# Cross attention and a 16-expert feed-forward: tokens scattered to fixed regions per expert, group by group, and the shared expert divided before and behind the experts

**Profile.** The page is one execution under the profiler, slowest core; times in us unless marked ns, Lnnn a source line. Parts: engine busy times, 40 slices in busy tenths (PEclk is TensorE's granted clock), DMA queues, the critical chain, the costliest instruction groups (busy, mean ns, idle before and its releaser), DMA issues.

```text
span 295.2 us, 5910 instructions
## 1 busy us (share of the span) xinstructions
PE 261.3 (89%) x1652; PEld 230.9 (78%) x1653; DVE 184.4 (62%) x523; ACT 127.1 (43%) x337; POOL 137.9 (47%) x182
## 2 busy tenths in 40 slices
PE   0989999999999989899999995999999999997630
PEld 0968789899999967699999995687878787885630
DVE  0589797889898843599977663144445444442544
ACT  0164456554646444323332330265656555663300
POOL 9001059844453543003776774055555565565270
PEclk9999999999999999999999999599999999999975
DMA  6999990101010159900232332425454554432894
GB/s 209 390 380 335 319 25 21 36 19 36 18 36 20 37 166 330 394 38 18 92 110 76 108 109 95 123 89 165 146 161 143 152 173 145 160 126 89 268 405 182
DMA packets 33991, 43.83 MB, mean 148 GB/s; under 512 B 9041, under 2 KB 26962, under 8 KB 33970
## 3 DMA queue, kind: packets, MB, share of 16 engines
q1 hardware_dynamic: 30032, 32.62, 36.8%
q0 software_dynamic: 3792, 10.43, 9.5%
q10 hardware_dynamic: 146, 0.53, 0.6%
HBM read 22.69 MB, written 18.77 MB: 140 GB/s over the span
## 4 chain that ended last, share of the span: by engine, by line
PE 36%; POOL 16%; issue 16%; DMA 10%; POOLq 8%; DVE 7%; ACT 3%; SPq 1%; DVEq 0%; ACTq 0%
PE quad L724 13%; POOL tokens_by_expert L470 10%; PE result L736 7%; POOLq L400 4%; PE turned L718 4%; DMA we_sb<-results 3%; POOLq L402 3%; POOL probs L409 2%; DMA attn_w<-in_wk 2%; PE quad L630 2%; DMA expert_bufs<-tokens_by_expert 2%; PE quad L730 2%; POOL wsi_low L416 2%; DMA tokens_by_expert<-xn_all,pos 2%; DMA results<-expert_bufs 2%
## 5 line engine op out<-in xcount | busy, mean ns | idle before, releaser
L476 POOL DMA_INDIRECT results<-expert_bufs x47 | 45.1, 959 | 45.1 <-ACT expert_bufs L941 45.1
L724 PE MATMUL quad<-we_sb,expert_bufs 128*128 x188 | 50.4, 392 | 0.0
L409 POOL TENSOR_TENSOR probs<-probs,srec 128x616 f32<-128x616 f32 x16 | 19.4, 1215 | 55.0 <-DVE srec L1058 55.0
L1271 DVE SCALAR_TENSOR_TENSOR expert_bufs<-expert_bufs,quad 128x128 f32<-128x128 f32 x47 | 13.5, 287 | 45.8 <-ACT expert_bufs L933 45.8
L570 PE MATMUL result<-vo_sb,pt_sb 128*128 128x256 f32 (+3 forms) x160 | 37.3, 380 | 0.8 <-ACT pt_sb L836 0.8
L651 PE MATMUL quad<-x2t_high,wsi_high 128*128 128x256 f32 x128 | 36.5, 285 | 0.6 <-ACT expert_bufs L941 0.6
L470 POOL DMA_INDIRECT tokens_by_expert<-xn_all,pos x32 | 31.9, 996 | 9.9 <-issue 9.1
L651 PE MATMUL quad<-x2t_high,wsi_low 128*128 128x256 f32 x128 | 35.9, 280 | 0.0
L651 PE MATMUL quad<-low,wsi_high 128*128 128x256 f32 x128 | 35.7, 279 | 0.0
L724 PEld LDWEIGHTS quad<-we_sb,expert_bufs 128*128 128x128 f32 x188 | 33.1, 196 | 3.2 <-issue 0.4
L570 PEld LDWEIGHTS result<-vo_sb,pt_sb 128*128 128x128 f32 (+1 forms) x160 | 29.3, 190 | 4.6 <-ACT pt_sb L836 1.1
(11 more groups left out here) (164 smaller groups left out, 583.8 us busy)
## 6 DMA issues: line engine op xcount, KB each, us to landing
we_sb<-in_w_expert SPq DMA_DIRECT2D x4, 1536.0 KB, 9.3
expert_bufs<-tokens_by_expert SPq DMA_DIRECT2D x47, 130.0 KB, 2.2
tokens_by_expert<-filler SPq DMA_DIRECT2D x1, 6016.0 KB, 32.3
xn_all<-xn SPq DMA_DIRECT2D x16, 128.0 KB, 2.0
xn_all<-results SPq DMA_DIRECT2D x4, 512.0 KB, 7.8
we_sb<-results SPq DMA_DIRECT2D x4, 512.0 KB, 8.5
x_all<-in_x SPq DMA_DIRECT2D x3, 512.0 KB, 10.2
out_x<-x_all SPq DMA_DIRECT2D x3, 512.0 KB, 4.0
```

The costliest lines, as they stand in the source:

```text
L409: pool.tensor_tensor(p3, p3, srec[:, par, :].unsqueeze(2).to_broadcast([P, H, M]), ALU.mult).then_inc(S["probs_set"], 1)
L476: pool.indirect_dma_start(results_dram, bass.IndirectOffsetOnAxis(xs[:, t % XS_RING, D:D + 1].bitcast(U32), 0), ys[:, t % YS_RING, :], Non ...
L724: last = mm(quad[:, 0, par, 0:2 * P], xst[:, par, k, :], we_flat[:, bass.ds(off + k * 2 * P, 2 * P)], start=(k == 0), stop=(k == KD - 1))
L1271: v.scalar_tensor_tensor(ega[:, par, :], eth[:, par, :], 1.0, quad[:, 0, par, 0:P], ALU.add, ALU.mult).then_inc(S["ega_set"], 1)
```

**Starting point.**

| what | before |
|---|---|
| median of 3 runs (lowest, highest) | 298.34 us (296.83, 298.82) |
| profiled execution: its own time, its span | 296.9 us, 295.2 us |
| mean granted TensorE clock | 0.967 |
| TensorE busy (matmul) | 261.3 us, 89% |
| VectorE, ScalarE, GpSimd busy | 184.4, 127.1, 137.9 us |
| scatters of the tokens, GpSimd | 32, 996 ns each |
| results scattered, GpSimd | 47, 959 ns each |
| fill of the list in DRAM | 6016 KB, 32.3 us to landing |
| written to and read from HBM | 18.77 MB, 22.69 MB |

**Reference program.**

```python
x = x + attention(layernorm(x), ctx)      # 8 heads of 64, Wq, Wk, Wv, Wo, bo
xt = layernorm(x).reshape(-1, 256)
gates = softmax(xt @ Wg.T)                # 16 experts
scores, inds = top_k(gates, 2)
scores = scores / sum(scores)
g = einsum('td,ehd->teh', xt, We_gate)
u = einsum('td,ehd->teh', xt, We_up)
y_all = einsum('teh,edh->ted', silu(g) * u, We_down)
y = sum(take_along_axis(y_all, inds, 1) * scores)
shared = silu(xt @ Ws_gate.T) * (xt @ Ws_up.T) @ Ws_down.T   # 512 wide
out = x + y + sigmoid(xt @ Wsg.T) * shared
```

**Patch.** Every expert owns a region of 17 blocks of 128 rows in DRAM, with its first row known beforehand, so a group of four tiles can be scattered once its own ranks are known. The attention loop, now written out step by step, also makes logits, choice, ranks and positions of groups 0 to 2 (the last of these ends behind the loop), and issues 12 of the 32 scatters in its steps 10 to 15. The filled list is replaced by 31 constant blocks; 16 of them are copied, DRAM to DRAM, to the end of each expert's rows once the final counts are known, the others stand for unused tiles. Expert tiles are loaded from rows read from a table. First and second choices have their own copies of the rows. The first layer norm's application goes from VectorE to ScalarE, two of the small operations of the second one from GpSimd to VectorE. Four shared groups run before the experts and four behind them.

```diff
-    NG_FIRST = NG - 1
-    ADDED = T // G4 - 1
+    NG_FIRST = 4
...
-    xs_dram = nc.dram_tensor("tokens_by_expert", (ET * P, XW), F32, kind="Internal").ap()
-    results_dram = nc.dram_tensor("results", ((2 * T + ET) * P, D), F32, kind="Internal").ap()
-    LOOP0, LOOP1 = 4, T - 4
+    REGION = T * P + P
+    CONST0 = E * REGION
+    CONST_BLOCKS = 2 * E - 1
+    xs_dram = nc.dram_tensor("tokens_by_expert", (CONST0 + CONST_BLOCKS * P, XW), F32, kind="Internal").ap()
+    results_dram = nc.dram_tensor("results", ((2 * T + CONST_BLOCKS) * P, D), F32, kind="Internal").ap()
...
+        def second_rows(g):
+            return rows1 if g < 2 else rows0[:, (g - 2) * G4:(g - 1) * G4, :]
+        def second_rows_free(eng, g):
+            if g >= 1:
+                eng.wait_ge(scattered[0][1] if g == 1 else scattered[g - 2][0], 16 * G4)
...
+            const_rows = xs_dram[CONST0:, :].rearrange("(n p) d -> p n d", p=P)
+            sp.dma_start(const_rows[:, :, 0:D], filler[:, :].unsqueeze(1).to_broadcast([P, CONST_BLOCKS, D])).then_inc(S["rows_filled"], 16)
+            sp.dma_start(const_rows[:, :, D:XW], spare[:, :, :]).then_inc(S["rows_filled"], 16)
+            def copy_rows(g):
+                second_rows_free(sp, g)
+                for t in range(g * G4, (g + 1) * G4):
+                    sp.wait_ge(S["xn2_set"], t + 1)
+                    sp.dma_start(second_rows(g)[:, t % G4, 0:D], rows0[:, t, 0:D]).then_inc(copied[g], 16)
...
+            sp.wait_ge(S["pads_known"], 1)
+            for e in range(E):
+                row = sp.value_load(pad_row[0:1, e:e + 1], min_val=0, max_val=CONST0)
+                block_row = CONST0 + (E - 1 + e) * P
+                sp.dma_start(xs_dram[bass.ds(row, P), :], xs_dram[block_row:block_row + P, :]).then_inc(S["padded"], 16)
+            def load(t):
+                row = sp.value_load(tile_row[0:1, t:t + 1], min_val=0, max_val=CONST0 + (E - 2) * P)
+                sp.dma_start(xs[:, t % XS_RING, :], xs_dram[bass.ds(row, P), :]).then_inc(xs_in[t % XS_RING], 16)
...
+            for g in range(TG):
+                for c in range(2):
+                    sp.wait_ge(scattered[g][c], 16 * G4)
+            sp.wait_ge(S["padded"], 16 * E)
+            sp.wait_ge(S["experts_set"], 2)
+            for t in range(XS_RING):
+                load(t)
...
-            def rstd_and_offset(t, par, static=False):
-                v, y, off = (z[:, par:par + 1] for z in (var2, rstd2, offset2))
-                pool.wait_ge(S["moments2_set"], t + 1)
-                if not static or t >= 2:
-                    pool.wait_ge(S["xn2_set"], t - 1)
-                pool.tensor_tensor(v, moments2[:, par, 1:2], eps[:, :], ALU.add)
-                pool.drain()
-                pool.tensor_tensor(y, v, exponent[:, :], ALU.pow)
-                pool.drain()
-                pool.tensor_scalar(off, moments2[:, par, 0:1], y, -1.0, ALU.mult, ALU.mult).then_inc(S["rstd2_set"], 1)
...
+            def rstd(t):
+                pool.wait_ge(S["var2_set"], t + 1)
+                pool.tensor_tensor(rstd2[:, t:t + 1], var2[:, t:t + 1], exponent[:, :], ALU.pow).then_inc(S["rstd2_set"], 1)
...
+            def stamp(g):
+                group = slice(g * G4, (g + 1) * G4)
+                pool.wait_ge(S["weights_set"], g + 1)
+                pool.tensor_copy(rows0[:, group, D + 1], w12[:, 0, group]).then_inc(S["stamped"], 1)
+                second_rows_free(pool, g)
+                pool.iota(second_rows(g)[:, :, D].bitcast(I32), pattern=[[1, G4]], base=T * P + g * G4,
+                          channel_multiplier=T).then_inc(S["stamped"], 1)
+                pool.tensor_copy(second_rows(g)[:, :, D + 1], w12[:, 1, group]).then_inc(S["stamped"], 1)
+                pool.wait_ge(S["pos_set"], g + 1)
+                pool.wait_ge(S["stamped"], 3 * (g + 1))
+            def scatter(g, c, tiles):
+                if c == 1 and tiles[0] == 0:
+                    pool.wait_ge(copied[g], 16 * G4)
+                rows = second_rows(g) if c else rows0[:, g * G4:(g + 1) * G4, :]
+                for n in tiles:
+                    t = g * G4 + n
+                    pool.indirect_dma_start(xs_dram, bass.IndirectOffsetOnAxis(pos[:, c, t:t + 1], 0),
+                                            rows[:, n, :], None).then_inc(scattered[g][c], 16)
+            def step(t):
+                if t + 1 < T:
+                    normalize(t + 1, (t + 1) % 2)
+                if 1 <= t <= T:
+                    rstd(t - 1)
+                if t < SPLIT_STEPS:
+                g, part_no = (t - 10) // G4, (t - 10) % G4
+                if t >= 10 and t < T:
+                    if part_no == 0:
+                        if g == 0:
+                            pool.wait_ge(S["rows_filled"], 32)
+                        stamp(g)
+                    scatter(g, part_no // 2, range(part_no % 2 * 2, part_no % 2 * 2 + 2))
+            for t in range(T + 1):
+                step(t)
+            scatter(1, 1, range(G4))
+            for g in range(2, TG):
+                stamp(g)
+                for c in range(2):
+                    scatter(g, c, range(G4))
...
+            def ranks(g, at):
+                pe.wait_ge(S["picked_set"], g + 1)
+                if g >= 1:
+                    pe.wait_ge(S["before_set"], g)
+                out4 = at.rearrange("p (t e) -> p t e", e=E)
+                last = mm(at, earlier[:, :], picked[:, g * G4:(g + 1) * G4, :].rearrange("p t e -> p (t e)"), start=True, stop=False)
+                if g >= 1:
+                    last = mm(out4, ones[:, :], picked_before[:, g, :].unsqueeze(1).to_broadcast([P, G4, E]), start=False, stop=False)
+                for n in range(G4 - 1):
+                    later = G4 - 1 - n
+                    last = mm(out4[:, n + 1:, :], ones[:, :], picked[:, g * G4 + n, :].unsqueeze(1).to_broadcast([P, later, E]),
+                              start=False, stop=(n == G4 - 2))
+                last.then_inc(S["ranks_in_ps"], 1)
...
+            def step(t):
+                turn_probs(t)
+                if t + 2 < T:
+                    scores(t + 2)
+                if t + 3 < T:
+                    turn_x(t + 3)
+                if t >= 6:
+                    pe.wait_ge(S["x2t_low_set"], t - 2)
+                if t >= 6 and t % G4 == 2:
+                    if t == 6:
+                        pe.wait_ge(S["ws_split"], len(ws_slices))
+                    logits((t - 6) // G4, result_1)
+                if t >= 7 and t % G4 == 3:
+                    turn_logits((t - 7) // G4, result_1)
+                if t >= 9 and t % G4 == 1:
+                    pe.wait_ge(S["consts_set"], 1)
+                    ranks((t - 9) // G4, result_1[:, 0:G4 * E])
+                attend(t)
+                if t >= 6 and t % G4 == 2:
+                    pe.wait_ge(S["lt_set"], (t - 6) // G4 + 1)
+                if t >= 7 and t % G4 == 3:
+                    pe.wait_ge(S["lg_set"], (t - 7) // G4 + 1)
+                if t >= 9 and t % G4 == 1:
+                    pe.wait_ge(S["ranked"], (t - 9) // G4 + 1)
+                if t >= 2:
+                    turn_xn2(t - 2)
...
+            shared_in(NG_FIRST)
+            for g in range(NG_FIRST + 1, NG):
                 shared_in(g)
-            for g in range(NG_FIRST, NG):
-                shared_out(g)
+                shared_out(g - 1)
+            shared_out(NG - 1)
...
+            def apply1(t):
+                act.wait_ge(S["norm1_set"], 1 if t < G4 else 2)
+                act.wait_ge(S["xt_in_ps"], t - 1)
+                nc.scalar.activation(xn1[:, t % 2, :], x_all[:, t, :], ACT.Identity, bias=offset1[:, t:t + 1],
+                                     scale=rstd1[:, t:t + 1]).then_inc(S["xn1_set"], 1)
...
+            def norm2_var(t):
+                dve.wait_ge(S["moments2_set"], t + 1)
+                v.tensor_scalar(var2[:, t:t + 1], moments2[:, t, 1:2], LN_EPS, None, ALU.add).then_inc(S["var2_set"], 1)
+            def norm2_offset(t):
+                dve.wait_ge(S["rstd2_set"], t + 1)
+                v.scalar_tensor_tensor(offset2[:, t:t + 1], moments2[:, t, 0:1], -1.0, rstd2[:, t:t + 1], ALU.mult,
...
+            def choose(l, top, c, between=nothing):
+                linked(v.tensor_reduce(top, l, AX, ALU.max))
+                linked(v.tensor_tensor(eq[:, :, :], l, te(top), ALU.is_equal))
+                linked(v.tensor_tensor(eq[:, :, :], eq[:, :, :], rank_first[:, :].unsqueeze(1).to_broadcast([P, G4, E]), ALU.mult))
+                marked(v.tensor_reduce(pick[:, :], eq[:, :, :], AX, ALU.max))
+                between()
+                wait_marked()
+                linked(v.tensor_tensor(oh[:, c, :, :], eq[:, :, :], te(pick[:, :]), ALU.is_equal))
...
+            def choose_second(g, between=nothing):
+                group = slice(g * G4, (g + 1) * G4)
+                linked(v.scalar_tensor_tensor(lg2[:, :, :], oh[:, 0, :, :], MASKED, lg[:, group, 0:E], ALU.mult, ALU.add))
```

(101 more changed lines are left out.)

592 lines of the change are left out of this document (253 added, 339 removed).

**Estimate beforehand.** TensorE was taken to set the pace almost everywhere: free at 160 us, experts until 243, then 34.3, 2.3 and 6.5 us to 286, and about 3 us for timed runs, giving 289 us, range 281 to 298.

**Effect.** Run time went up by 1.2%.

The changed kernel takes 300.1 us (median of 20 runs, 298.0 to 302.8) against 296.2 us before (median of 20, 294.6 to 298.8): a ratio of 1.0122, with a 95% interval of 1.0095 to 1.0150. It is slightly slower. The profiled executions of the changed kernel (302.8 us, the longest of its twenty) and of the later one with the offset moved (303.7 us, median 299.3) are disturbed ones, which the ratios leave out, so their stages add up to some 3 to 4 us more than the median.

The account below looks back on a forecast made before the run.

Parts of the forecast that it names:

- TensorE would be free at 155.8 us ... so I add 4 us for stalls: 160.: Before the experts: 184.8 us less 3.3 idle and 25.7 of moved shared groups, plus 4 us for VectorE's routing stalls.
- VectorE's slack of 0.57 us a tile: In the attention loop: VectorE has 0.57 us free a tile and gains routing operations bound by waits.
- The strongest way to the other side: Routing and scatters delay nine tiles' softmax 1.5 us each, padding copies hold experts 5 us: 303 us; slower outcome chance 0.14.
- The last eight scatters and the padding copies should finish just before, about 155: Before the experts: the last eight scatters and sixteen DRAM-to-DRAM padding copies finish about 155 us, just before TensorE is free.
- experts take 85.4 us, less 2.7 for the clock: Expert stage: 85.4 us as before, less 2.7 us for the half clock at its start, ending at 243 us.
- the idle time and the lower clock that were to go: Around the experts' start: 3.3 us of idleness before and a half clock after, worth 2.7 us, can go.
- The division of the shared expert: Three shared groups, 25.7 us of TensorE's work, go from before the experts to behind them.
- The tail of four groups: Behind the experts: four shared groups take 34.3 us, the last hidden slice's wait 2.3, last shared product to end 6.5.
- the four terms that the prediction names for the end: Last shared product to kernel end: adds of 0.5, 1.2 and 1.3 us and a store of 3.2, given as 6.5 us.
- the forecast of 286: End of the profiled span: experts end at 243 us, then shared groups, hidden-slice wait and final adds and store: 286 us.
- The 3 us which the prediction added from the span to the time: Whole kernel: timed runs lie about 3 us above the profile's span, so 286 us becomes 289.

**Why the prediction was wrong.**

**The main cause.** VectorE could not take the routing inside the attention loop. Before the change TensorE was busy for 10.0 of 10 us there and VectorE for 8.86. With the routing VectorE was busy for 9.7 of 10 us in two of the four stretches with routing, and TensorE for 8.6 to 8.8; TensorE waited 6.5 us in all for one subtraction that VectorE makes behind the routing. With all of VectorE's routing of the twelve tiles left out, and the logits, ranks and scatters left in the loop, these waits fell to 1.5 us, the loop from 84.1 to 77.9 us, the shared work ahead of the experts ended at 159.7 us instead of 168.5, and the kernel took 294.2 us instead of 300.1.

**"TensorE would be free at 155.8 us ... so I add 4 us for stalls: 160."** This is the step that failed: the 4 us for the stalls by VectorE's routing. Without that routing TensorE was free at 159.7 us, with it at 168.5, so it cost 8.8 us in the profiled executions. The 155.8 us without any stall were not reached either: the 159.7 us are 3.9 us more, most of it in the loop (see what stays open). That 160 and 159.7 agree is chance, as the 160 include 4 us for the routing that was left out there.

The prediction took VectorE's slack of 0.57 us a tile and gave the routing a round 4 us without adding up its operations. By their durations in the trace, a group takes some 4.7 us of VectorE (3.0 the choice, 1.4 the positions, weights and counts, 0.3 two reads), since it is mostly operations with a fixed price: the comparison with the maximum took 0.43 us on all 16 tiles at once (256 elements a partition) and 0.23 us on a group of four (64 elements), so that four groups cost twice the one pass. Some 2.1 us a group come on top, in which VectorE's operations stood still beside GpSimd's division (1.09 instead of 0.22 us, 0.71 instead of 0.23, 1.03 instead of 0.28). The slack was larger than 0.57 us, since the change also takes the first norm's application, 0.46 us a tile, off VectorE: by an estimate from the 7.87 us of 10 in which it was busy just ahead of the routing, some 0.9 us a tile at the old pace of 4.85 us. Four tiles have 3.6 us of it for those 6.8, and the choice falls on two steps, each with the slack of one tile. Beside the run without that routing the first group took 2.6 us more, the second 3.6. The Trainium skill has this fixed price: "VectorE: DVE Perf Modes", section "The TRN2 errata — SBUF-src ops pay a fixed extra latency per instruction", gives (N + 151)/0.96 ns for a float32 addition of two tensors, checked there at 512 and 2048 elements. An estimate by it is 224 ns for 64 elements and 424 ns for 256, and the trace agrees with 0.23 and 0.43 us.

**The strongest way to the other side** in the prediction was this one (routing on VectorE and scatters on GpSimd delay the softmax of nine tiles by 1.5 us each, the padding copies hold the experts; 303 us). It named the right mechanism at 13.5 us and 5 us; measured were 6.2 us in the loop, 8.8 by the end of the shared groups, and 0.8 to 3.5 us at the experts' start. It deserved far more than the chance it got, 0.14 for any slower outcome. For GpSimd's scatters in the loop there is no sign: they stayed in the run without VectorE's routing, where TensorE was busy for all of each 10 us up to 100 us, in which the first four were issued, and waited 1.5 us in all behind VectorE's operations.

**"The last eight scatters and the padding copies should finish just before, about 155"; "experts take 85.4 us, less 2.7 for the clock".** Wrong by the issue time. The last scatter was issued at 160.3 us. SyncE reads one row number from a table and issues one copy, sixteen times, 1.3 us each: 20.8 us from 142.6 us on, so the loads of the first tiles were issued at 166.3 us. TensorE stood still for most of the 3.5 us up to its first product, and its granted clock over the ten microseconds from 168 us was 0.83; before the change it was 0.79 over thirteen. So the idle time and the lower clock that were to go stayed in this execution: from the last shared matmul to the last product of an expert it took 89.2 us where 83 were forecast, 3.5 of it ahead of the first product and 85.8 behind. With half of the copies issued from ScalarE's queue and the row copies of the third group ahead of the weights, the first product came 0.8 us behind the shared work and the kernel took 298.2 us, 1.9 less. The Trainium skill ("DMA: Bandwidth & Descriptors", section "Rules for kernel authors") says that spreading DMAs over queues only saves issue time of the sequencers; here just that was short, and the issue of the copies in SyncE's queue fell from 20.8 to 10.9 us.

**The division of the shared expert** did what was forecast. Undone alone, in the changed kernel, it raised the time from 300.1 to 307.6 us. The tail of four groups was forecast at 43.1 us and took 43.2. Of the 25.7 us taken from the front, 17.8 went into the tail (43.2 us instead of 25.4) and 7.5 were gained in the time. The agreement of the tail is part chance: the four terms that the prediction names for the end add up to 6.2 us, not to its 6.5, and in the trace GpSimd's additions held VectorE for 5.2 us there, worth 1.2 us of the time.

**The sum.** All of the change but the division cost 11.3 us (307.6 with the division undone, 296.2 before), the division gave 7.5 us back, and the kernel is 3.9 us slower. The profiled span of 301.0 us is 15 us above the forecast of 286: 8.5 by the end of the shared work, 6.3 at the experts, 0.2 in the tail. The 3 us which the prediction added from the span to the time were 1.8 us in the same execution (302.8 against 301.0); they came from a median of three runs, 298.3 us, where twenty gave 296.2. The gain hoped for from scattering early, an earlier start of the experts, needed TensorE free early; it was kept waiting by VectorE instead.

**What stays open.** Of the 11.9 us by which the loop grew, 2.9 are moved logits and 6.2 went with VectorE's routing. The last 2.8 us are spread over steps without routing too: even with VectorE's routing left out, tiles came 4.95 to 5.3 us apart, but for the steps with logits, where they came 4.85 apart before. Their cause was not found. VectorE's wait for GpSimd's reciprocal root before the softmax shift (0.76 us a tile) looked like the cause and was not: with the two operations exchanged the tiles ahead of the routing still came 5.1 to 5.2 us apart, and VectorE waited for ScalarE's exponentials instead. ScalarE's added normalization, 0.6 us a tile in front of them, is the next suspect; it was not tried. That kernel was still 0.8 us (medians) to 2.3 us (ratios) faster than the changed one, unexplained.

**What to carry to other kernels.**

Before moving work into a loop, add up, engine by engine, what each engine does in one pass of the loop and what it would get, operation by operation, at its fixed price: an engine that is not on the chain of waits but is busy for eight or nine tenths of the time, as VectorE was here, can become the limit with the first thing that it is given. Cutting one pass over all data into groups so that it can start early multiplies small operations, and pays only where the engine that runs them has time. A table-driven list of small DMAs has a length of its own, count times issue time on its queue, and has to be put into the sum as such.

**What the runs showed of the hardware.**

VectorE's operations with two inputs in SBUF stood still while GpSimd divided or added two large tensors. The masked logits took 1.09 us beside GpSimd's division and 0.22 us away from it; three shared subtractions took 2.44, 1.98 and 2.03 us beside its additions and 0.42 us without them. An operation with one input in PSUM (0.42 us, at 74.07 us) or with a single input (0.21 us, at 74.40 us) was not held beside the division from 74.06 to 75.28 us, and neither was one with two inputs in SBUF (0.23 us, at 75.39 us) beside GpSimd's reciprocal root of one element a partition. The Trainium skill's "GPSIMD Engine Reference", section "1. Specifications", states it: GpSimd's SBUF interfaces are shared with VectorE, with contention for VectorE instructions that have two SBUF inputs, among others. What I had not expected is how little it cost: taking 5.2 us of such holds away in the tail gave 1.2 us, since TensorE's own work was the limit there, and moving the routing away from them in the loop left the time where it was.

The same wait of TensorE was followed by a lower clock in some executions and not in others. Five profiled executions, four with the loop of the changed kernel and one with two operations of VectorE exchanged in it, had a wait of 2.8 us before the third logits. In three of them the granted clock was then 0.50 from 116 to 118 us, and the loops were 85.3 to 85.7 us long; in two it stayed at 1.00, and they were 84.1 and 84.3 us long. A difference of a microsecond or two between two loops has to be read beside the clock of the stretch.

Runs of the changed kernel spread over 4.8 us (298.0 to 302.8). From the first to the last expert product the profiled executions of the nine kernels with the same code for the experts took 82.5 to 85.8 us. The 95% interval of a ratio was 0.28% to either side with twenty runs and 0.56% (1.7 us) with four, so a difference of a microsecond between two kernels of this family is not seen with four runs.
